# Element order of the query halves: row by row, 32 tokens in a run, instead of token by token across 16 rows

## The edit

Both access patterns of the query groups get their two inner dimensions swapped: the 16 rows become the outer loop, the 32 tokens of a row the inner one. The same element lands at the same address as before, and the number of elements in an instruction is the same. Before, consecutive elements were read from consecutive f32 addresses and written 256 float16 elements (512 bytes) apart; after, they are read 16 f32 elements (64 bytes) apart and written in 16 runs of 32 contiguous float16. It applies to `high` (ScalarE, one input, one output) and `low` (VectorE, the f32 unit and the float16 high half as inputs, the low half as output) of groups 0 and 1, four instructions in a chunk, 32 in all. Keys are untouched.

```diff
         def part_of(g, part, n, b):
 
             if g >= 2:
                 return kparts[:, g - 2, part, b]
-            return qparts[:, g, part].rearrange("p (r c) -> p c r", r=16)[:, bass.ds(n * 32, 32), :]
+            return qparts[:, g, part].rearrange("p (r c) -> p r c", r=16)[:, :, bass.ds(n * 32, 32)]
 
         def unit_of(g):
-            return qn[:, g % 2] if g >= 2 else qn[:, g % 2].rearrange("p (c r) -> p c r", r=16)
+            return qn[:, g % 2] if g >= 2 else qn[:, g % 2].rearrange("p (c r) -> p r c", r=16)
```

## What the kernel has to compute

```python
qkv = einsum('oc,bcs->bos', w_qkv, layer_norm_over_channels(x))   # 3 x 8 heads x 32 rows, 4096 tokens
q, k, v = split(qkv)
q = q / max(norm(q), 1e-12)                # norm over the 32 rows of a head, for each token
k = k / max(norm(k), 1e-12)
attn = softmax(q @ k.T * temperature)      # 4096 x 4096 for each head
out  = attn @ v
```

## The kernel as it stood

| what | value |
|---|---|
| median of 3 runs | 2826.51 us |
| the profiled execution, its own time | 2817.49 us |
| its span in the trace | 2815.6 us |
| mean granted TensorE clock over the span | 0.945 |
| TensorE busy | 2517.6 us (89%) |
| VectorE busy | 1873.1 us (67%) |
| ScalarE busy | 1410.6 us (50%) |
| GpSimd busy | 263.9 us (9%) |

### Its profile

One profiled execution on the slowest core, in us unless ns is written; L12 is line 12 of the kernel. 1 busy time (PEld: TensorE's weight loads), 2 busy tenths in 40 slices (PEclk: granted clock), 3 DMA queues, 4 the chain that ended last, 5 costly groups with the idle time before them and its releaser, 6 DMA issues. The chain is left out here.

```text
span 2815.6 us, 38771 instructions
## 1 busy us (share of the span) xinstructions
PE 2517.6 (89%) x14444; PEld 1227.8 (44%) x14444; DVE 1873.1 (67%) x3073; ACT 1410.6 (50%) x1575; POOL 263.9 (9%) x248
## 2 busy tenths in 40 slices
PE   6995999999999999999885999787764997999998
PEld 4662222222222222222252555464542775666666
DVE  3664888888888888888646999464643664434663
ACT  2444999999999999999501111103300221223211
POOL 2220000000000000000020000031023212522000
PEclk9897999999999999999987999898976999999999
DMA  1113000000010000000103110000021000100000
GB/s 56 45 52 112 9 8 8 9 8 9 23 53 9 9 8 9 8 8 1 64 0 106 45 45 15 1 1 5 1 69 9 4 2 4 4 2 3 8 23 30
DMA packets 55105, 62.40 MB, mean 22 GB/s; under 512 B 19234, under 2 KB 45090, under 8 KB 54434
## 3 DMA queue, kind: packets, MB, share of 16 engines
q1 hardware_dynamic: 50594, 59.23, 6.6%
q0 software_dynamic: 4352, 1.06, 0.9%
HBM read 42.99 MB, written 17.27 MB: 21 GB/s over the span
## 5 line engine op out<-in xcount | busy, mean ns | idle before, releaser
L607 ACT ACTIVATE program_residual<-attention_s_ps,attention_neg_bound 128x1024 f32<-128x1024 f32 x684 | 712.9, 1117 | 37.2 <-PE attention_s_ps L525 20.6
L525 PE MATMUL attention_s_ps<-attention_q_stack,k_stacks 128*128 128x512 f16 x2048 | 521.2, 383 | 32.4 <-DMA attention_q_stack<-qk_scratch 24.0
L525 PEld LDWEIGHTS attention_s_ps<-attention_q_stack,k_stacks 128*128 128x128 f16 x2048 | 158.6, 98 | 515.1 <-ACT program_residual L607 242.6
L607 ACT ACTIVATE attention_probs<-attention_s_ps,attention_neg_bound 128x1024 f32<-128x1024 f32 x340 | 357.0, 1117 | 18.0 <-PE attention_s_ps L525 9.6
L537 PE MATMUL attention_o_ps<-program_residual,v_all 128*32 128x512 f32 x2736 | 328.9, 598 | 0.0
L631 DVE TENSOR_TENSOR attention_quad_sums<-attention_half_sums 128x1024 f32<-128x1024 f32 x256 | 313.6, 1225 | 8.8
L624 DVE TENSOR_TENSOR attention_half_sums<-program_residual 128x1024 f32<-128x1024 f32 x172 | 204.4, 1220 | 50.6 <-ACT program_residual L607 50.6
L624 DVE TENSOR_TENSOR attention_half_sums<-attention_probs,program_residual 128x1024 f32<-128x1024 f32 x172 | 204.4, 1219 | 42.9 <-ACT program_residual L607 42.9
L624 DVE TENSOR_TENSOR attention_half_sums<-program_residual,attention_probs 128x1024 f32<-128x1024 f32 x168 | 199.6, 1219 | 42.2 <-ACT attention_probs L607 42.2
L537 PE MATMUL attention_o_ps<-attention_probs,v_all 128*32 128x512 f32 x1360 | 163.5, 598 | 0.0
L2545 PE MATMUL dense_hidden_ps<-graph_normed,experts_w_sb 128*128 128x512 f32 x320 | 153.6, 605 | 9.3 <-ACT dense_hidden L2571 8.0
(11 more groups left out here) (447 smaller groups left out, 3317.2 us busy)
## 6 DMA issues: line engine op xcount, KB each, us to landing
k_stacks<-qk_scratch SPq DMA_DIRECT2D x64, 128.0 KB, 2.9
attention_q_stack<-qk_scratch SPq DMA_DIRECT2D x64, 128.0 KB, 2.9
expert_raw<-in_edges SPq DMA_DIRECT2D x16, 512.0 KB, 5.0
qkv_x_in<-in_x SPq DMA_DIRECT2D x8, 512.0 KB, 4.5
qk_scratch<-qkv_k_parts SPq DMA_DIRECT2D x32, 128.0 KB, 2.0
program_residual<-in_x SPq DMA_DIRECT2D x1, 4096.0 KB, 12.9
keys_scratch<-expert_key_chunk SPq DMA_DIRECT2D x8, 512.0 KB, 3.0
experts_w_sb<-in_ew SPq DMA_DIRECT2D x2, 2048.0 KB, 11.6
```

The costliest lines, as they stand in the source:

```text
L525: mm = nc.tensor.matmul(s_ps[:, n % AHEAD, i], kst[:, j, t * P:(t + 1) * P], qst[:, G % 2, j], start=True, stop=True)
L607: nc.scalar.activation(slot(n), s_ps[:, n % AHEAD], ACT.Exp, bias=nbias[:, h:h + 1], scale=1.0 / (QS * KS)).then_inc(exp_done, 1)
```

## Expected

The query stage was taken as an engine-to-engine chain of eight chunks, paced by scattered float16 writes. Gains of 12 us, 1.5 us and 3 us made about 16 us, 0.6% of the span: 2810 us, between 2796 and 2826 us.

## Timing with the edit

The kernel now needs 0.98% less time.

The kernel after took 2801.3 us, the median of four runs from 2792.47 to 2803.71 us, against 2824.31 us before (four runs, 2814.17 to 2842.78 us). The ratio estimated from the runs is 0.9902, with a 95% interval of 0.9874 to 0.9929 (the quotient of the two medians is 0.9919). The profiled execution took 2803.14 us, its span is 2800.3 us.

The account below looks back on a forecast made before the run.

Parts of the forecast that it names:

- An instruction falls to about 1.1 us: Query stage, 32 scattered-write instructions: each takes 1.1 us on both engines with scattered f32 reads, losing about 1.5 us.
- The case for slower: Query stage: scattered f32 reads cost 3.6 us an instruction, kernel about 2835 us; slower by over 1% had chance 0.04.
- `high` of group 1 and `low` of group 0 count once, 1.5 us a chunk: Query chunks: the two start together, so one pair on the path gives 1.5 us a chunk, 12 us in eight.
- `high` of group 0 is off the path: Query chunks, ScalarE: it runs under matrix products, so shortening it was counted as no gain.
- `low` of group 1 runs beside the next spread and product, and counts in the last chunk alone: Query chunks, VectorE: hidden beside TensorE's work except in the last chunk, where no product follows; 1.5 us more.
- A shorter idle may spare some of the slow product, 3 us for the stage: Query stage, TensorE: less idle may shorten the slow product of 3.62 us that follows; 3 us allowed for the stage.
- Nothing changes in attention: Attention, after the query stage: no change there, so nothing was added to the sum of about 16 us.

## Review

### Why the prediction was right in its direction, and too small

The forecast was 2810 us, between 2796 and 2826 us, from a sum of about 16 us: 12 us from one pair of instructions (`high` of group 1 and `low` of group 0, which run at the same time) in each of eight chunks, 1.5 us from `low` of group 1 in the last chunk, 3 us from TensorE's clock. Measured were 2801.3 us, a median 23.0 us lower, and a query stage that ends 24.9 us earlier (226.1 instead of 251.0 us).

The main cause of the outcome: the float16 writes 512 bytes apart were replaced by f32 reads 64 bytes apart, which take 1.01 to 1.12 us instead of 2.48 to 2.74 us for 512 elements, and this shortened two things in a chunk, not one. It took about 1.6 us off TensorE's wait for ScalarE ahead of the square sums of group 3. And behind that wait it shortened two chains that run side by side up to the spread of group 3, the product by which TensorE passes the reciprocal lengths to VectorE and which needs the unit of group 2 done: TensorE, at the low clock, was free for it 5.4 to 5.7 us after the length of group 2 in five of seven places (6.8 and 7.0 us in the other two) and is free after 4.0 us now; VectorE, with `low` of group 1 in its way, had that unit ready after 5.1 to 5.3 us and has it after 3.7 to 3.9 us now.

- *An instruction falls to about 1.1 us.* Right. The estimate came from a reduction that reads 16 bytes apart in 1.06 us; reading 64 bytes apart took 1.07 us on ScalarE and 1.02 us on VectorE. The case for slower, scattered reads dearer than the scattered writes at 3.6 us an instruction (a loss of 1 us a chunk, though the forecast said "gain"), did not come about. The Trainium skill, SBUF — State Buffer, in its section Door 1: The DMA port swizzle, says that SBUF has lines of 16 bytes and that each access that crosses to a new line pays a penalty. This trace agrees as far as a penalty goes, 1.07 us against 0.63 us for `high` with contiguous reads and writes; but the scattered writes, which cross a line with each element too, took 2.59 us. So the number of lines crossed does not set the price alone. Whether the side (write or read) or the step (512 or 64 bytes) makes the difference stays open, as no kernel had one without the other.
- *`high` of group 1 and `low` of group 0 count once, 1.5 us a chunk.* Right. TensorE's wait for ScalarE fell from 1.98 to 0.42 us. With `high` of group 0 and `low` of group 1 in runs and this wait filled with constant matrix products, a chunk took 23.5 us, against 21.9 us with the whole change: the pair is worth 1.6 us.
- *`high` of group 0 is off the path.* Right: scattered or not, a chunk took 23.2 us while `low` of group 1 was scattered.
- *`low` of group 1 runs beside the next spread and product, and counts in the last chunk alone.* True of the trace before, and the step that failed. It was hidden only because TensorE was slow at that place. With all but this `low` in runs TensorE's clock was 1.00 there, and TensorE now waited 10.4 us in all for VectorE behind that `low`; a chunk took 23.2 us, and 21.9 us with the whole change. So it was worth 1.3 us in each chunk: the seven stretches from the length of group 2 to the next chunk's second product took 53.9 us in all with it scattered and 44.7 us with it in runs, 9.2 us for which the sum had nothing.
- *A shorter idle may spare some of the slow product, 3 us for the stage.* The mechanism was right: filling the idle with constant products, with all else as before, raised the granted clock of the stretch from between 0.56 and 0.79 to 1.00 in all seven places. The size was near: those stretches fell from 58.6 to 54.1 us, by 4.5 us. What was wrong is the thought that the term stands by itself. The short `low` alone left the six stretches behind a long idle at 50.6 us (50.4 us before); the clock and the short `low` together, with the pair still scattered, brought all seven to 45.0 us.
- *Nothing changes in attention.* Right: the end of the stage moved by 24.9 us and the last load of queries by 24.5 us.

Something was given back as well. In two of the eight chunks before and in four after, the last product, that of group 3, took 3.3 to 3.7 us instead of 1.96 us, at a granted clock of 0.53 to 0.58; after, a chunk with one is 1.7 to 1.8 us longer. The other kernels had two to four of these. What brings them on stays open: they come after several microseconds of unbroken work of TensorE, and they occurred also where the idle was filled (three) or short (four), so that idle alone does not explain them; no kernel was made to tell.

In the profiled pair another 9.6 us were lost behind the attention, nearly all of it across two layer norms that are the same in both. The remainder behind the stage took between 2563.4 and 2583.2 us in five further kernels that are alike there, so this is not put down to the change.

### What to carry to other kernels

Before an instruction is called hidden, ask what hides it and whether the same change makes that shorter: of two chains of nearly equal length, cutting one gives little or nothing, cutting both gives their whole gain. Where an order of elements has to be turned between two layouts, try letting the reads jump and keeping the writes in runs: for float16 results from f32, reads 64 bytes apart took 1.02 to 1.08 us and writes 512 bytes apart 2.59 us on both engines here. An idle of TensorE can cost as much again behind it: with the short `low` of group 1 in place, filling an idle of 2 us took 1.2 to 3.0 us off each stretch that followed. So price the clock of that stretch, with the other engines' work beside it.

### What the runs showed of the hardware

ScalarE and VectorE took the same time for the scattered writes, 2585 and 2587 ns in the mean, though VectorE read a second, equally scattered float16 operand; with contiguous writes the same number of elements took 630 and 779 ns (819 ns after). On ScalarE the write was the only thing scattered, so there the writes set the pace. On VectorE the write and the float16 read were scattered alike, and no run separates them.

The idle of TensorE ahead of the square sums was followed by the low clock every time it was near 2 us, and by none when it was 0.3 to 0.5 us: the first products of the seven chunks that follow such an idle took 2.4 to 3.6 us in the kernel before, and 1.88 us in all seven after. In between the length of the idle alone does not tell. In the last chunk an idle of 1.50 us, ahead of the last spread, came with a spread of 1.13 us at a granted clock of 1.00 in the kernel after, and one of the same length with a spread of 2.04 us at 0.50 in the kernel with the pair scattered and the wait filled.
